# w3 through four staging slots, and the first half's last norm inside the second stage 1

## The chip, the cores and the metric

One Trainium2 chip, eight NeuronCores in two dies of four. All eight run the same program on different tokens and exchange nothing. The metric is the device time of the slowest core, in microseconds.

## The reference

The input x has 16384 rows of 1024 (float32). They form one sequence. With L a layer norm without weights (eps 1e-5):

```python
Q, K, V = x @ wq.T, x @ wk.T, x @ wv.T             # 64 columns each
energy = K.T @ V                                   # 64 x 64, over all tokens
x = L(x + sqrt(3 / 64) * (Q @ energy) @ wo.T)
h = silu(x @ w1.T * s1) * (x @ w2.T * s2)          # 4096 columns
h = gelu(h @ h1.T * sh1)                           # 4096 x 4096, exact gelu
h = gelu(h @ h2.T * sh2)                           # 4096 x 4096
y = L(x + h @ w3.T * s3)                           # back to 1024 columns
```

The weights w1, w2, h1, h2 and w3 hold -1, 0 and 1; s1 to s3 are one scale for each output column.

## The kernel before, in words

Each core reads all of x to form the 64 x 64 energy (the opening stage, some 210 us), and then works through its own 2048 tokens in two halves of 1024 (h = 0, 1). The order of every engine is written out by hand; engines meet at semaphores alone.

A half has four stages. *Stage 1* (L341 on TensorE, L632 on ScalarE, which the profile calls ACT, L916 on VectorE, DVE) makes silu(w1 x) * (w2 x) in 64 parts: part m is 16 matmuls of 512 columns; ACT does the SiLU of the part and DVE the product (L922), which raises s_hv. From part 3 on TensorE waits for the product of three parts before (L348), since three pairs of PSUM banks go round. The parts come two to a chunk of w12. Two *hidden* stages (L412) multiply by h1 and h2 with a seven-product scheme of block sums: 128 units for a half, each of 28 matmuls, with DVE's sums of weights and combinations of products. Then *last* (L435), the w3 stage: 512 matmuls for 8 tiles of 128 tokens. Tiles 0 to 3 go side by side, as the 16 chunks of w3 come in: chunks 0 and 1 first (32 matmuls), then chunk after chunk (16 matmuls each, L463 waits for its cast), and chunks 14 and 15 together at the end (L467), tile after tile. Tiles 4 to 7 then run from the finished weights, 64 matmuls each; each waits for the sum of the tile four before it (L474), whose PSUM it takes.

Weights are float32 in HBM and go in chunks of 1 MB (128 x 2048): chunks 0 to 31 of a half are w12, 32 to 95 h1, 96 to 159 h2, 160 to 175 w3; n counts them over both halves. The sync engine (SP) issues them in order, each after a wait that its slot is free (load_chunk, L261 to L275). A chunk lands in the staging tile WST, which has two slots (n % 2), and is cast to bfloat16: w12 and w3 by DVE (cast, L740), h1 and h2 by ACT (cast_unit, L623). The load of chunk n waits for the cast of chunk n - 2:

```python
ph, pc = (n - NS) // PER_HALF, (n - NS) % PER_HALF     # L266, NS = 2
```

The cast w12 and hidden weights lie in a ring WR (three units of 3584 bfloat16 columns); w3's lie elsewhere, in S, over block sums that are done by then. So WR lies idle from the last hidden product of a half (s_pr at 224 or 448) until DVE casts the next half's first chunk of w12. DVE casts chunks 160 to 162 within the last hidden unit group, then combines the last products (combine, L889), and casts 163 to 175 one by one as they land.

After its matmuls a tile is finished by *final*: DVE (L799) scales PSUM by s3 (L805), adds the residual and sums the row (L808), then forms mean, variance and factors from 128 x 1 columns (statistics L753, factors L763) and applies them (L813); ACT (L595) squares the row for the variance (L555), takes the root (L560; SiLU, root and GELU each need a table load on ACT when another was in use), and issues the store of y after DVE's application. In half 0 DVE does tiles 0 to 6, casts the next half's first three chunks, and then does *final* of tile 7; ACT does all eight in order; only then come the two engines to stage 1 of half 1. In half 1 tile 7 is done in two column halves (final_halves). The residual tiles and the scales s3 come by DMAs that ACT issues.

Of the kernel before, what the change touches and what calls it, by code (L numbers as in the profile page):

```python
# [47 lines left out]
PRODUCTS = ((6, 0), (0, 1), (5, -1), (1, 2), (3, 3), (4, -2), (2, 4))  # L48
J1, J3, J2, J4, J6, J5, J7 = range(7)
UNIT = 7 * 512  # L50

_CACHE = {}


def build():
# [25 lines left out]
    def sem(name):  # L81
        return EE(nc.semaphore(name))
# [108 lines left out]
        sem("s_rs"), sem("s_nmr"), sem("s_x1b"), sem("s_ln"), sem("s_tp"), sem("s_te"))  # L191
    s_lna, s_yl = sem("s_lna"), sem("s_yl")
    s_nmb, s_ssb = sem("s_nmb"), sem("s_ssb")
    s_wl, s_cast = sems("s_wl", NS), sem("s_cast")
    s_m1, s_sil, s_hv = sem("s_m1"), sem("s_sil"), sem("s_hv")


# [4 lines left out]
        sem("s_c"), sem("s_gel"))  # L202
    s_w3, s_s3 = sem("s_w3"), sem("s_s3")

    def wst(n):
        return WST[:, (n % NS) * CH:(n % NS + 1) * CH]

    def wr1(c):
        return WR[:, ((c + 3) % NB) * CH:((c + 3) % NB + 1) * CH]
# [29 lines left out]
    with nc.Block() as block:  # L239
# [9 lines left out]
        @block.sync  # L249
        def _(s_):  # L250
            def load_x(g):
                if g >= 4:
                    s_.wait_ge(s_xc, g - 3)
                if g < NG - 1:
                    s_.dma_start(out=xst(g), in_=xg[g]).then_inc(s_xl[g % 4], 16)
                else:
                    for i in range(4):
                        s_.dma_start(out=xst(g)[:, i * 1024:(i + 1) * 1024],
                                     in_=xg[g][:, i * 1024:(i + 1) * 1024]).then_inc(s_xe[i], 16)

            def load_chunk(n):  # L261
                h, c = n // PER_HALF, n % PER_HALF
                src = (w12[c] if c < 32 else h1[c - 32] if c < 96 else
                       h2[c - 96] if c < 160 else w3[c - 160])
                if n < NS:
                    s_.wait_ge(s_kc, 2)  # L266
                else:
                    ph, pc = (n - NS) // PER_HALF, (n - NS) % PER_HALF
                    if pc < 32:
                        s_.wait_ge(s_cast, 48 * ph + pc + 1)  # L270
                    elif pc < 160:
                        s_.wait_ge(s_wc, 128 * ph + pc - 31)
                    else:
                        s_.wait_ge(s_cast, 48 * ph + pc - 127)
                s_.dma_start(out=wst(n), in_=src).then_inc(s_wl[n % NS], 16)  # L275

            def load_xnat(t):
                s_.dma_start(out=xnat(t), in_=xn[t * 128:(t + 1) * 128, :]).then_inc(s_xn[t], 16)

            s_.dma_start(out=WST[:, 0:1536], in_=kqv).then_inc(s_kql, 16)  # L280
            load_x(0)
            s_.dma_start(out=WST[0:D, CH:CH + E], in_=wot).then_inc(s_wol, 16)
            for g in range(1, 4):
                load_x(g)
            s_.dma_start(out=SC[:], in_=scv).then_inc(s_scl, 16)
            for g in range(4, NG):
                load_x(g)
            for t in range(4):
                load_xnat(t)
            load_chunk(0)  # L290
            load_xnat(4)
            load_xnat(5)
            load_chunk(1)
            load_xnat(6)
            load_xnat(7)
            for n in range(NS, 2 * PER_HALF):
                load_chunk(n)
            s_.wait_ge(s_ln, 16)
            s_.dma_start(out=y[OWN - 128:OWN, 0:512],
                         in_=xz(23)[:, 0:512]).then_inc(s_xzs[2], 16)  # L300
            for u in range(21, 24):
                s_.wait_ge(s_xzs[u % 3], 16 * (u // 3 + 1))
            s_.wait_ge(s_yl, 16)
# [248 lines left out]
        def _(s):  # L552
# [69 lines left out]

            def cast_unit(h, n):  # L623
                c = PER_HALF * h + 32 + n
                s.wait_ge(s_wl[c % NS], 16 * (c // NS + 1))
                if n >= 3:
                    wait_unit(s, h, n - 3)
                else:
                    s.wait_ge(s_m1, chunk_done(h, (28, 30, 31)[n]))
                s.copy(wru(n, 0, 4), wst(c)).then_inc(s_wc, 1)  # L630

            def stage1(h):  # L632
                for m in range(64):
                    c, g = stage1_part(h, m)
                    oc = out_chunk(c)
                    M = 64 * h + m
                    if h == 0 and (m == 2 or m == 3):
                        put_first(2 * m)
                        put_first(2 * m + 1)
                    if h == 0 and 8 <= m < 40 and m % 4 == 3:  # L640
                        prep(8 + (m - 8) // 4)
                    s.wait_ge(s_m1, M + 1)
                    if M >= 2:
                        s.wait_ge(s_hv, M - 1)
                    s.activation(TS[:, (m % 2) * 512:(m % 2 + 1) * 512], pair(m)[:, 0:512],  # L645
                                 AF.Silu, bias=0.0, scale=SC[:, oc:oc + 1]).then_inc(s_sil, 1)
                    if h == 0 and 8 <= m < 40 and m % 4 == 0:
                        k = 8 + (m - 8) // 4
                        square(k, xz(k - 8), DUMP)
                        root(k)  # L650
                    if h == 0 and m % 4 == 1 and m // 4 < 8:
                        k = m // 4
                        s.wait_ge(s_sum, k + 1)
                        s.dma_start(out=x1s[k * 128:(k + 1) * 128, :],
                                    in_=xnat(k)).then_inc(s_xns, 16)
                    if m == 61:
                        cast_unit(h, 0)
                cast_unit(h, 1)
# [61 lines left out]
            for h in range(2):  # L720
                stage1(h)
                hidden(h, 0)
                hidden(h, 1)
                s.wait_ge(s_pr, 224 * (h + 1))
                s.dma_start(out=S3B, in_=s3v).then_inc(s_s3l, 16)
                load_xz(8 + 8 * h)
                load_xz(9 + 8 * h)
                for tile in range(8):
                    if h == 1 and tile == 7:
                        final_halves()  # L730
                        break
                    final(h, tile)
                    if h == 0 and tile == 0:
                        s.wait_ge(s_x1ts, 16)
                        s.dma_start(out=X1T, in_=x1t).then_inc(s_x1tl, 16)

        @block.vector
        def _(v):

            def cast(h, c):  # L740
                n = PER_HALF * h + c
                v.wait_ge(s_wl[n % NS], 16 * (n // NS + 1))
                if c >= 160:
                    wait_unit(v, h, 124 + (c - 160) // 5)
                    v.tensor_copy(w3b(c - 160), wst(n)).then_inc(s_cast, 1)  # L745
                    return
                if c >= NB:
                    v.wait_ge(s_m1, chunk_done(h, c - NB))
                elif h == 1:
                    v.wait_ge(s_pr, 224)  # L750
                v.tensor_copy(wr1(c), wst(n)).then_inc(s_cast, 1)  # L751
# [44 lines left out]

            def final(h, tile):  # L799
                k = 16 + 8 * h + tile  # L800
                u = 8 + 8 * h + tile
                a = 8 * h + tile
                ps = P[W3PAIR[tile % 4]]
                v.wait_ge(s_w3, a + 1)
                v.tensor_tensor(ps[:], ps[:], S3B, ALU.mult).then_inc(s_s3, 1)  # L805
                v.wait_ge(s_s3, a + 1)
                v.wait_ge(s_xzl[u % 3], 16 * (u // 3 + 1))
                v.scalar_tensor_tensor(xz(u), xz(u), RS[:, a:a + 1], ps[:], ALU.mult, ALU.add,  # L808
                                       accum_out=NM[:, k:k + 1]).then_inc(s_sum, 1)
                v.wait_ge(s_sum, k + 1)  # L810
                statistics(k, 1)
                factors(k, 1)
                v.tensor_scalar(xz(u), xz(u), RS[:, k:k + 1], NMR[:, k:k + 1], ALU.mult,  # L813
                                ALU.add).then_inc(s_ln, 1)
# [101 lines left out]
            def stage1(h):  # L916
                for m in range(64):
# [5 lines left out]
                        r0(oc // 16, g, oc % 16), pair(m)[:, 512:1024], SC[:, 32 + oc:33 + oc],  # L923
                        TS[:, (m % 2) * 512:(m % 2 + 1) * 512], ALU.mult,
                        ALU.mult).then_inc(s_hv, 1)
                    if h == 0 and m < 8:
                        if m == 0 or m >= 4 and m < 7:
                            cast(0, 3 if m == 0 else m)
                    elif g == 0 and c + 3 < 32:
                        cast(h, c + 3)  # L930
# [66 lines left out]
            for h in range(2):  # L997
# [4 lines left out]
                    cast(h, 160 + j)  # L1002
                v.wait_ge(s_s3l, 16 * (h + 1))
                for tile in range(7):
                    final(h, tile)
                if h == 0:
                    for c in range(3):
                        cast(1, c)
                    final(0, 7)
                else:  # L1010
                    final_halves()

# [54 lines left out]
```

## Time and profile before

| | us |
|---|---|
| three runs | 2814.83, 2489.17, 2673.21 |
| their median | 2673.21 |
| the profiled execution | 2491.35 |
| span of its slowest core (core 2), first to last instruction | 2489.8 |
| spans of the eight cores | 2475.8 to 2489.8 |

The profile shows one execution, with a trace of each core; unless another is named, rows are of core 2. Times are from the start of the core's span. PE is TensorE's matmul, PEld its weight load. In rows in order of time the first two columns are the start and the length in us of a group of equal instructions, and in brackets is the idle time of the engine before the group, with what ended it. The time of the profiled execution is 1.55 us above its span.

### The profile page before, as it was taken

To read this page: it belongs to the slowest core of one execution; us is meant where nothing else is said; L and a number is where in the kernel's file an instruction comes from. 1 tells how busy PE (TensorE), PEld (TensorE's weight loads), DVE (VectorE), ACT (ScalarE), POOL (GpSimd) and SP (SyncE) were. 2 spreads that over 40 slices of the span, in tenths; PEclk is the share of its full clock that TensorE was granted. 3 is DMA by queue.
4 is the path that set the end of the run, shared out by engine and by line. 5 is a ranking of instruction groups with operands and counts; after the bars stand their busy time and mean duration, and the time that the engine had idled before them with its cause. 6 is when DMAs were issued, how large, how long until landed. Compare 5 with 4: busy or idle time off the path is not lost.

```text
span 2489.8 us, 31793 instructions; the slowest of 8 cores (2475.8 to 2489.8 us)
## 1 busy us (share of the span) xinstructions
PE 2360.0 (95%) x11586; PEld 1118.9 (45%) x11586; DVE 1250.4 (50%) x2217; ACT 911.0 (37%) x940; POOL 0.7 (0%) x7
## 2 busy tenths in 40 slices
PE   5557999999999999999989999999999999999998
PEld 4554444444444444444434444444444444444443
DVE  3335565545455754545434454545454755544534
ACT  1004442344444444444301222344454444444401
POOL 0000000000000000000000000000000000000000
PEclk8667999999999999999999999999999999999999
DMA  9998765454545454454575444444545454444563
GB/s 319 341 343 276 227 226 194 152 180 158 187 173 182 159 179 169 170 186 157 202 258 172 167 152 153 152 170 169 186 155 184 162 178 181 172 172 167 193 238 119
DMA packets 66185, 478.18 MB, mean 192 GB/s; under 512 B 7344, under 2 KB 7472, under 8 KB 16752
## 3 DMA queue, kind: packets, MB, share of 16 engines
q1 hardware_dynamic: 57392, 441.80, 50.8%
q10 hardware_dynamic: 8640, 34.34, 4.1%
q8 instruction: 95, 1.56, 0.3%
q14 instruction: 58, 0.48, 0.1%
HBM read 457.24 MB, written 18.87 MB: 191 GB/s over the span
## 4 chain that ended last, share of the span: by engine, by line
PE 81%; DMA 11%; DVE 5%; issue 1%; ACT 1%; SPq 0%; DVEq 0%; ACTq 0%
PE P L425 58%; PE P L361 17%; DMA R<-xg 7%; PE P L437 5%; DMA WST<-w 3%; DVE S L848 2%; DVE S L745 1%; DVE S L974 1%; DVE T L848 1%; DVE WR L848 1%; ACT WR L630 0%; DVE P L848 0%; DMA WST<-h 0%; DVE R L794 0%; DVE S L774 0%
## 5 line engine op out<-in xcount | busy, mean ns | idle before, releaser
L425 PE MATMUL P<-S,WR 128*128 128x512 bf16 x5120 | 1189.8, 379 | 4.1 <-DVE WR L848 2.2
L848 DVE TENSOR_TENSOR WR<-WR 128x512 bf16<-128x512 bf16 (+1 forms) x1024 | 434.4, 486 | 683.3 <-ACT WR L630 682.4
L425 PEld LDWEIGHTS P<-S,WR 128*128 128x128 bf16 x5120 | 500.4, 98 | 610.0 <-issue 7.7
L630 ACT CAST WR<-WST 128x2048 bf16<-128x2048 f32 x256 | 484.4, 1896 | 519.2 <-PE P L425 401.2
L425 PE MATMUL P<-R,WR 128*128 128x512 bf16 x2048 | 525.6, 379 | 1.1 <-ACT R L663 1.1
L361 PE MATMUL P<-R,WR 128*128 128x512 bf16 x2048 | 447.0, 380 | 5.3 <-ACT R L566 2.4
L361 PEld LDWEIGHTS P<-R,WR 128*128 128x128 bf16 x2048 | 199.4, 98 | 248.0 <-issue 11.8
L425 PEld LDWEIGHTS P<-R,WR 128*128 128x128 bf16 x2048 | 200.2, 98 | 243.3 <-issue 2.1
L663 ACT ACTIVATE R<-P,SC 128x512 bf16<-128x512 f32 x256 | 169.9, 687 | 300.5 <-DVE P L848 300.5
L437 PE MATMUL P<-S,R 128*128 128x512 bf16 x1024 | 225.1, 382 | 9.5 <-DVE S L745 9.5
L645 ACT ACTIVATE T<-P,SC 128x512 f32<-128x512 f32 x128 | 86.9, 687 | 278.0 <-PE P L361 277.5
L922 DVE SCALAR_TENSOR_TENSOR R<-P,SC,T 128x512 bf16<-128x512 f32 x128 | 95.8, 749 | 184.3 <-ACT T L645 184.3
L506 PE MATMUL P<-S 128*128 128x128 bf16 x992 | 100.2, 292 | 91.9 <-DVE S L974 91.9
L437 PEld LDWEIGHTS P<-S,R 128*128 128x128 bf16 x1024 | 100.6, 99 | 133.6 <-issue 15.8
L506 PEld LDWEIGHTS P<-S 128*128 128x128 bf16 x992 | 93.8, 137 | 95.0 <-issue 95.0
L848 DVE TENSOR_TENSOR T<-T,P 128x512 f32<-128x512 f32 x192 | 131.1, 683 | 9.8 <-PE P L425 3.5
L974 DVE CAST S<-R 128x4096 bf16<-128x4096 f32 x31 | 71.1, 2294 | 127.2 <-DMA R<-xg 123.5
L848 DVE TENSOR_TENSOR P<-T,P 128x512 f32<-128x512 f32 x192 | 127.3, 694 | 13.7 <-DVE T L848 0.5
L848 DVE TENSOR_TENSOR S<-R 128x512 bf16<-128x512 bf16 (+1 forms) x200 | 102.1, 577 | 0.0
L555 ACT ACTIVATE R<-R 128x1024 bf16<-128x1024 f32 x15 | 15.8, 1057 | 194.8 <-DVE R L808 194.8
L751 DVE CAST WR<-WST 128x2048 bf16<-128x2048 f32 x64 | 77.8, 1218 | 10.9 <-DMA WST<-w 10.7
L745 DVE CAST S<-WST 128x2048 bf16<-128x2048 f32 x32 | 39.1, 1226 | 81.4 <-DMA WST<-w 81.4
(71 smaller groups left out, 445.8 us busy)
## 6 DMA issues: line engine op xcount, KB each, us to landing
WST<-h SPq DMA_DIRECT2D x256, 1024.0 KB, 5.8
WST<-w SPq DMA_DIRECT2D x96, 1024.0 KB, 6.0
R<-xg SPq DMA_DIRECT2D x31, 2048.0 KB, 22.5
R<-x1s ACTq DMA_DIRECT2D x16, 512.0 KB, 4.4
y<-R ACTq DMA_DIRECT2D x15, 512.0 KB, 2.9
S<-xn SPq DMA_DIRECT2D x8, 512.0 KB, 21.7
R<-xn ACTq DMA_DIRECT2D x8, 512.0 KB, 5.8
x1s<-S ACTq DMA_DIRECT2D x8, 512.0 KB, 5.8
```

What stands on the lines that cost most here:

```text
L361: mm = t.matmul(ps[:, w * 512:(w + 1) * 512], W[:, w * 1024 + e * 128:w * 1024 + (e + 1) * 128], X1T[:, e * HALF + g * 512:e * HALF + g * ...
L425: mm = t.matmul(bank(pi, j), wru(n, b)[:, i * 128:(i + 1) * 128], operand(st, f, 4 * u + i), start=(u == 0 and i == 0), stop=(u == 3 and i ...
L437: return t.matmul(P[W3PAIR[tile % 4]][:, e * 512:(e + 1) * 512], r0(ic // 16, tile // 4, ic % 16)[:, (tile % 4) * 128: (tile % 4 + 1) * 12 ...
L506: mm = t.matmul(kvp(g)[:, i * 128:(i + 1) * 128], xbf(g, c * 512 + i * 128, c * 512 + i * 128 + 128), KQVB[:, c * 192:c * 192 + 128], star ...
L630: s.copy(wru(n, 0, 4), wst(c)).then_inc(s_wc, 1)
L645: s.activation(TS[:, (m % 2) * 512:(m % 2 + 1) * 512], pair(m)[:, 0:512], AF.Silu, bias=0.0, scale=SC[:, oc:oc + 1]).then_inc(s_sil, 1)
L663: s.activation(dst, b, AF.Gelu, bias=0.0, scale=SC[:, 64 + 32 * st + oc:65 + 32 * st + oc]).then_inc(s_gel, 1)
L745: v.tensor_copy(w3b(c - 160), wst(n)).then_inc(s_cast, 1)
L751: v.tensor_copy(wr1(c), wst(n)).then_inc(s_cast, 1)
L848: return v.tensor_tensor(out, a, b, op)
L922: v.scalar_tensor_tensor(r0(oc // 16, g, oc % 16), pair(m)[:, 512:1024], SC[:, 32 + oc:33 + oc], TS[:, (m % 2) * 512:(m % 2 + 1) * 512], A ...
L974: v.tensor_copy(xbf(g, 0, 4096), xst(g)).then_inc(s_xc, 1)
```

## The change

Two edits.

The first gives w3 four staging slots. A function slot_of names the slot of every chunk: chunks up to 164 keep the two slots of WST in turn, chunks 165 and 166 go to slots 2 and 3, and from there slots 1, 0, 2, 3 are used in turn. Slots 2 and 3 are the first 4096 float32 columns of WR. The load of 165 and of 166 waits for the last hidden product of the half (s_pr); any other load waits for the cast of the chunk that was in its slot before. Waits on a slot's loads go by tables of that order (SLOT, BEFORE, LOADS).

The second splits DVE's *final* into final_sum (scaling, residual, row sum) and final_norm (statistics, factors, application). For tile 7 of half 0 only the sum stays where it was. The norm, on ACT and on DVE, comes after part 3 of the second half's stage 1: on ACT behind the SiLU of that part, on DVE behind its product.

The diff, without its blank lines:

```diff
--- before.py
+++ after.py
@@ -48,6 +48,20 @@
 PRODUCTS = ((6, 0), (0, 1), (5, -1), (1, 2), (3, 3), (4, -2), (2, 4))
 J1, J3, J2, J4, J6, J5, J7 = range(7)
 UNIT = 7 * 512
+def slot_of(c):
+    j = c - 160
+    return c % 2 if j < 5 else (2, 3, 1, 0)[(j - 5) % 4]
+SLOT = [slot_of(n % PER_HALF) for n in range(2 * PER_HALF)]
+BEFORE = [max([p for p in range(n) if SLOT[p] == SLOT[n]], default=-1)
+          for n in range(2 * PER_HALF)]
+LOADS = [SLOT[:n + 1].count(SLOT[n]) for n in range(2 * PER_HALF)]
 _CACHE = {}
@@ -191,7 +205,7 @@
         sem("s_rs"), sem("s_nmr"), sem("s_x1b"), sem("s_ln"), sem("s_tp"), sem("s_te"))
     s_lna, s_yl = sem("s_lna"), sem("s_yl")
     s_nmb, s_ssb = sem("s_nmb"), sem("s_ssb")
-    s_wl, s_cast = sems("s_wl", NS), sem("s_cast")
+    s_wl, s_cast = sems("s_wl", 4), sem("s_cast")
     s_m1, s_sil, s_hv = sem("s_m1"), sem("s_sil"), sem("s_hv")
@@ -202,8 +216,11 @@
         sem("s_c"), sem("s_gel"))
     s_w3, s_s3 = sem("s_w3"), sem("s_s3")
+    WRF = WR[:].bitcast(F32)
     def wst(n):
-        return WST[:, (n % NS) * CH:(n % NS + 1) * CH]
+        i = SLOT[n]
+        return WST[:, i * CH:(i + 1) * CH] if i < 2 else WRF[:, (i - 2) * CH:(i - 1) * CH]
     def wr1(c):
         return WR[:, ((c + 3) % NB) * CH:((c + 3) % NB + 1) * CH]
@@ -264,15 +281,17 @@
                        h2[c - 96] if c < 160 else w3[c - 160])
                 if n < NS:
                     s_.wait_ge(s_kc, 2)
+                elif c == 165 or c == 166:
+                    s_.wait_ge(s_pr, 224 * (h + 1))
                 else:
-                    ph, pc = (n - NS) // PER_HALF, (n - NS) % PER_HALF
+                    ph, pc = BEFORE[n] // PER_HALF, BEFORE[n] % PER_HALF
                     if pc < 32:
                         s_.wait_ge(s_cast, 48 * ph + pc + 1)
                     elif pc < 160:
                         s_.wait_ge(s_wc, 128 * ph + pc - 31)
                     else:
                         s_.wait_ge(s_cast, 48 * ph + pc - 127)
-                s_.dma_start(out=wst(n), in_=src).then_inc(s_wl[n % NS], 16)
+                s_.dma_start(out=wst(n), in_=src).then_inc(s_wl[SLOT[n]], 16)
             def load_xnat(t):
                 s_.dma_start(out=xnat(t), in_=xn[t * 128:(t + 1) * 128, :]).then_inc(s_xn[t], 16)
@@ -622,7 +641,7 @@
             def cast_unit(h, n):
                 c = PER_HALF * h + 32 + n
-                s.wait_ge(s_wl[c % NS], 16 * (c // NS + 1))
+                s.wait_ge(s_wl[SLOT[c]], 16 * LOADS[c])
                 if n >= 3:
                     wait_unit(s, h, n - 3)
                 else:
@@ -644,6 +663,8 @@
                         s.wait_ge(s_hv, M - 1)
                     s.activation(TS[:, (m % 2) * 512:(m % 2 + 1) * 512], pair(m)[:, 0:512],
                                  AF.Silu, bias=0.0, scale=SC[:, oc:oc + 1]).then_inc(s_sil, 1)
+                    if h == 1 and m == 3:
+                        final(0, 7)
                     if h == 0 and 8 <= m < 40 and m % 4 == 0:
                         k = 8 + (m - 8) // 4
                         square(k, xz(k - 8), DUMP)
@@ -726,8 +747,9 @@
                 load_xz(8 + 8 * h)
                 load_xz(9 + 8 * h)
                 for tile in range(8):
-                    if h == 1 and tile == 7:
-                        final_halves()
+                    if tile == 7:
+                        if h == 1:
+                            final_halves()
                         break
                     final(h, tile)
                     if h == 0 and tile == 0:
@@ -739,7 +761,7 @@
             def cast(h, c):
                 n = PER_HALF * h + c
-                v.wait_ge(s_wl[n % NS], 16 * (n // NS + 1))
+                v.wait_ge(s_wl[SLOT[n]], 16 * LOADS[n])
                 if c >= 160:
                     wait_unit(v, h, 124 + (c - 160) // 5)
                     v.tensor_copy(w3b(c - 160), wst(n)).then_inc(s_cast, 1)
@@ -796,7 +818,7 @@
-            def final(h, tile):
+            def final_sum(h, tile):
                 k = 16 + 8 * h + tile
                 u = 8 + 8 * h + tile
                 a = 8 * h + tile
@@ -808,6 +830,10 @@
                 v.scalar_tensor_tensor(xz(u), xz(u), RS[:, a:a + 1], ps[:], ALU.mult, ALU.add,
                                        accum_out=NM[:, k:k + 1]).then_inc(s_sum, 1)
                 v.wait_ge(s_sum, k + 1)
+            def final_norm(h, tile):
+                k = 16 + 8 * h + tile
+                u = 8 + 8 * h + tile
                 statistics(k, 1)
                 factors(k, 1)
                 v.tensor_scalar(xz(u), xz(u), RS[:, k:k + 1], NMR[:, k:k + 1], ALU.mult,
@@ -923,6 +949,8 @@
                         r0(oc // 16, g, oc % 16), pair(m)[:, 512:1024], SC[:, 32 + oc:33 + oc],
                         TS[:, (m % 2) * 512:(m % 2 + 1) * 512], ALU.mult,
                         ALU.mult).then_inc(s_hv, 1)
+                    if h == 1 and m == 3:
+                        final_norm(0, 7)
                     if h == 0 and m < 8:
                         if m == 0 or m >= 4 and m < 7:
                             cast(0, 3 if m == 0 else m)
@@ -1002,11 +1030,12 @@
                     cast(h, 160 + j)
                 v.wait_ge(s_s3l, 16 * (h + 1))
                 for tile in range(7):
-                    final(h, tile)
+                    final_sum(h, tile)
+                    final_norm(h, tile)
                 if h == 0:
                     for c in range(3):
                         cast(1, c)
-                    final(0, 7)
+                    final_sum(0, 7)
                 else:
                     final_halves()
```

## Rows read from the trace of the kernel before

**Rows 1.** The page, its first part: busy us, share of span, instructions.

```profile
PE 2360.0 (95%) x11586; PEld 1118.9 (45%) x11586; DVE 1250.4 (50%) x2217; ACT 911.0 (37%) x940; POOL 0.7 (0%) x7
```

**Rows 2.** Spans and mean granted TensorE clock of the cores.

```profile
core 0: 2480.1 us, clock 0.972
...
core 2: 2489.8 us, clock 0.970
```

**Rows 3.** TensorE on core 2, first w3 stage and start of stage 1 after it.

```profile
1246.18 24.34 PE L437 MATMUL P<-S,R 128*128 128x512 bf16 x112
...
1280.23 13.97 PE L437 MATMUL P<-S,R 128*128 128x512 bf16 x64 [1.96 <-DVE S L745]
...
1303.04 65.23 PE L437 MATMUL P<-S,R 128*128 128x512 bf16 x288 [4.82 <-DVE S L745]
1368.11 10.52 PE L361 MATMUL P<-R,WR 128*128 128x512 bf16 x48
1381.07 19.10 PE L361 MATMUL P<-R,WR 128*128 128x512 bf16 x81 [2.44 <-DVE R L922]
```

**Rows 4.** TensorE on core 7, second w3 stage, in order of time.

```profile
2362.18 110.67 PE L437 MATMUL P<-S,R 128*128 128x512 bf16 x512
```

**Rows 5.** TensorE on core 0, both w3 stages (a few matmul records are missing).

```profile
1246.60 31.39 PE L437 MATMUL P<-S,R 128*128 128x512 bf16 x141
...
1362.85 37.50 PE L361 MATMUL P<-R,WR 128*128 128x512 bf16 x170
...
2360.25 48.51 PE L437 MATMUL P<-S,R 128*128 128x512 bf16 x220
2409.98 62.32 PE L437 MATMUL P<-S,R 128*128 128x512 bf16 x282 [1.22 <-DVE S L745]
```

**Rows 6.** TensorE on core 2, second w3 stage, in order of time.

```profile
2369.58 48.51 PE L437 MATMUL P<-S,R 128*128 128x512 bf16 x224
2419.68 62.32 PE L437 MATMUL P<-S,R 128*128 128x512 bf16 x288 [1.59 <-DVE S L745]
```

**Rows 7.** VectorE's casts of w3 in the first half: 163 and 164, 165, 175.

```profile
1248.92 2.35 DVE L745 CAST S<-WST 128x2048 bf16<-128x2048 f32 x2
1261.98 1.23 DVE L745 CAST S<-WST 128x2048 bf16<-128x2048 f32 x1 [10.71 <-DMA WST<-w]
...
1301.66 1.23 DVE L745 CAST S<-WST 128x2048 bf16<-128x2048 f32 x1 [3.92 <-DMA WST<-w]
```

**Rows 8.** Stretches of core 2: length, engines' busy us, granted clock, DMA share, GB/s.

```profile
5.00:185.00 180.00, 103.16 (x1000) 91.73 (x1000) 63.72 (x30) 19.09 (x32) 0.00 (x0) 0.71 1.00 339
1264.00:1303.00 39.00, 31.17 (x143) 13.48 (x140) 12.27 (x10) 0.00 (x0) 0.00 (x0) 0.99 0.79 268
1303.00:1313.00 10.00, 9.96 (x33) 3.97 (x34) 3.01 (x6) 2.73 (x4) 0.00 (x0) 0.70 0.33 110
2388.00:2420.00 32.00, 30.41 (x142) 13.66 (x141) 11.10 (x10) 0.00 (x0) 0.00 (x0) 1.00 0.80 287
```

**Rows 9.** VectorE and ScalarE at tile 7 and the second stage 1.

```profile
1371.41 1.23 DVE L805 TENSOR_TENSOR P<-P,S 128x1024 f32<-128x1024 f32 x1
...
1374.19 1.06 ACT L555 ACTIVATE R<-R 128x1024 bf16<-128x1024 f32 x1 [14.96 <-DVE R L808]
...
1378.08 1.28 ACT L645 ACT_TABLE_LOAD   x1 [2.02 <-DVE R L813]
1379.37 1.26 ACT L645 ACTIVATE T<-P,SC 128x512 f32<-128x512 f32 x2
1380.17 0.75 DVE L922 SCALAR_TENSOR_TENSOR R<-P,SC,T 128x512 bf16<-128x512 f32 x1 [2.66 <-ACT T L645]
```

**Rows 10.** The staging tile, second w3 stage: durations ns and us to landing, min/median/max.

```profile
L745 DVE CAST S<-WST x16: 1219/1226/1228, 2357.3 to 2418.3; 128x2048 bf16<-128x2048 f32 x16
...
DMA to landing us min/median/max: 4.7/6.0/11.9
```

**Rows 11.** Instructions by line: busy us, mean ns, idle before.

```profile
L560 ACT ACT_TABLE_LOAD x10 | 12.8, 1283 | 4.4 <-DVE VAR L759 4.4
```

## The prediction

> **What bounds the kernel now.** I read the page's shares first, then the spans of the cores, then TensorE's instructions in order of time around the two w3 stages, then VectorE's, then the stretches with their DMA share. TensorE is busy 95% of the span on core 2 [rows 1], so an edit is worth only what it gives back in TensorE's own timeline. Core 2 sets the time with 2489.8 us and core 0 ends at 2480.1 [rows 2]: a gain on core 2 counts only down to the next core.
>
> On core 2 the first w3 stage starts at 1246.18 and stage 1 of the second half at 1368.11: 121.93 us for 512 matmuls [rows 3]. Core 7 runs the same 512 in the second half without a wait in 110.67 [rows 4]. So 11.26 us are lost, and the rows say how: four waits on VectorE's casts, of 1.96 and 4.82 us the longest two, and behind the last of them 288 matmuls in 65.23 us [rows 3] where they take 62.32 elsewhere [rows 5, 6], 2.91 more. The granted clock there has a mean of 0.70 over ten microseconds, a part of them at the lower level of 1.2 GHz; in the dense stretch of the second half it is 1.00, the 2.4 GHz level [rows 8].
>
> Why do the casts come late? After casts 163 and 164 VectorE waits 10.71 us for chunk 165, and from there casts 165 to 175 (the first at 1261.98, the last at 1301.66, eleven in all) come every 3.97 us [rows 7], while TensorE uses up a chunk, 16 matmuls, in 16 x 110.67 / 512 = 3.46. With two slots a load is issued only when a cast has freed one. The DMA engines are busy 0.79 of the stretch 1264 to 1303, at 268 GB/s, and 1.00 in the opening stage, at 339 GB/s [rows 8]; 268 / 0.79 is 339 again. So the slots, not the memory, set the pace.
>
> In the second half core 2 waits 1.59 us once: from 2369.58 to 2482.00 are 112.42 us [rows 6], 1.75 too many.
>
> The third loss lies where stage 1 of the second half begins. TensorE does parts 0 to 2 (48 matmuls, 10.52 us) and then waits 2.44 us for VectorE's first product [rows 3]. That product sits behind the whole norm of tile 7: scaling at 1371.41, square at 1374.19, table load for SiLU at 1378.08, SiLU at 1379.37, product at 1380.17 [rows 9]. From the start of stage 1 to the next w3 stage core 2 takes 2369.58 - 1368.11 = 1001.47 [rows 3, 6], core 0, which doesn't wait there, 2360.25 - 1362.85 = 997.40 [rows 5]: 4.07 lost, of which some 1.6 is again the clock behind the wait.
>
> **The change, part by part.** *Four slots.* Chunks 160 to 164 keep their slots and waits. 165 and 166 go to the idle ring and wait only for the last hidden product, so they are issued at about 1246.2; today 165 waits for cast 163 (1248.92 and 1.2 more [rows 7]). 167 and 168 follow on casts 163 and 164; from there each load waits for the previous cast of its slot, four chunks back or nearly so. On SP nothing is queued behind 165's new wait but later w3 chunks and the next half's first weights, whose own waits end later. No instruction is added on VectorE or TensorE; some casts read another tile.
>
> What must move after 1246.2 until the last cast: 11 chunks of 1.049 MB, the scales and two residual tiles from ACT's queue (1.57 MB), at most 0.3 MB of chunk 164: 13.4 MB. A load of 1 MB takes at least 4.7 us to land [rows 10], of which 1.049 MB at 339 GB/s are 3.1; 1.6 lie around the data, I take 2. At 339 GB/s: 39.5 + 2 + cast 1.23, so the last cast ends at 1246.2 + 42.7 = 1288.9. TensorE needs it after 14 x 16 = 224 matmuls, at 1246.18 + 224 x 0.2162 = 1294.6. That leaves 5.7 us, and no wait. The first new chunk is needed after 80 matmuls, at 1263.5, and should be cast by 1255. The other bound is the rate seen with two slots: at 268 GB/s the 13.4 MB take 50.0 us, the last cast ends at 1299.4, TensorE waits 4.8 us, and with the 2.91 of clock that is 7.7. The point between is 13.4 MB in 48.4 - 3.2 = 45.2 us, 296 GB/s. I take 339, the row of a full queue, since rate over share gives it too. In the second half, at its two-slot rate of 287 [rows 8], 46.7 + 3.2 = 49.9 us stand against 48.4, 1.5 late; at 339 nothing. A load is issued no later than today, so a loss by waits is excluded; one by slower casts too, since all 16 of the stage take 1219 to 1228 ns beside whatever traffic [rows 10].
>
> Late next in the stage is tile 4, which may start only when tile 0's sum is done. In the second half, with a short wait before it, this costs nothing: the 288 matmuls run through in 62.32 [rows 6].
>
> *The norm of tile 7.* Off the path before the first product go its statistics, factors, application, square, root and store. Let X be the end of tile 7 on TensorE (1368.11). The scaling and sum still wait for cast 2 and end near X + 6.0 (before the square at 1374.19 [rows 9]). SiLU may start at X + 3.5 with its table load, so the first product ends near X + 6.9; TensorE needs it at X + 10.5. No wait, with 3.6 us to spare: all 4.07 us go on core 2.
>
> The norm returns at part 3, where every instruction counts. SiLU 3 ends at about X + 14.6; from the square to the SiLU table load are 1378.08 - 1374.19 = 3.89 us [rows 9], with no root table load in them since that table was in place. Now it comes on top (1.28 [rows 11]), then the SiLU load, 1.28. So SiLU 4 starts at X + 14.6 + 3.89 + 2.56 = X + 21.1, where it could have started at X + 17.4, and its product ends 1.55 later (1379.37 to 1380.92 [rows 9]), at X + 22.6. TensorE needs it before part 7, at 7 x 3.46 = X + 24.2, 1.6 us on. Products 5 and 6 follow behind one cast each and end before X + 26, needed at X + 27.7 and later. So the cost is zero; without that cover it is what the chain is longer than 1.6 us, and some clock. It cannot gain.
>
> The Trainium skill, "ScalarE: Activation LUTs", section "What ACT_TABLE_LOAD costs", puts a drain of about 1.38 us on top of each load of 1.283. By it the two loads of part 3 would take 2.8 us more, TensorE would wait about 1.2 us there, and the time would be about 2476. The trace doesn't bear it out: load at 1378.08, SiLU at 1379.37 [rows 9], with nothing between.
>
> **Sum.** Core 2: 11.26 + 4.07 + 1.75 = 17.1, to 2472.7 us. Core 0 by the same working: 1362.85 - 1246.60 - 110.67 = 5.58 and 2409.98 + 62.32 - 2360.25 - 110.67 = 1.38 [rows 5], together 7.0, to 2473.1, so it is core 0 that sets the end. Span 2473.1; the profiled execution takes 2491.35 for a span of 2489.8, 1.55 around it: **2474.7 us**, 16.7 (0.7%) less. The runs shown have a median of 2673.21, 7% above the profiled execution, and a lowest of 2489.17, 0.1% below it; my figure belongs beside the lowest. As a ratio it is 0.993.
>
> **Rivals.** *The memory is the next bound.* All cores come into the stage at about one time and ask for more together than two slots let them. For it: the 268 and 287 GB/s seen there. Against it: the shares beside them. It decides below 296 GB/s; at the rates of today 7.7 + 1.5 come back: 2484.
>
> *The norm at part 3 becomes the wait.* If the chain is 3 us longer than my sum, part 7 waits 1.4 us, and with the 1.6 of clock that followed a wait of 2.44 it is 3: 2478. For it: a margin of only 1.6. Against it: all its durations are rows.
>
> *The change doesn't do what it says.* If loads still follow the casts in twos, as SP issues in order, or another core is held by something I haven't seen, the time stays at 2491. Against it: 165 and 166 wait for a product that ends before cast 163.
>
> *Slower: the clock.* With no gaps left on any core the granted clock could fall within the w3 stages. Place: two stages of 110.67 us. Price: at 0.70, the mean of a stretch that lies partly at the lower level [rows 8], each takes 158.1, 95 us more in all: 2570. From a mean of 221.3 / (221.3 + 16.7) = 0.93 on it decides. Against it: 1.00 in dense stretches, with all eight cores at the same work [rows 8]. The Trainium skill, "TensorE: Matmul & The Clock Gate", Part 1, speaks against the change here: with three or more dense cores on a die it expects 13/16 of the clock. By that the stages would take 272 us instead of 221, and the time would be 2526; the trace, with 1.00, disagrees.
>
> **How the numbers follow.** Both losses go, as forecast: 0.70; memory 0.14; norm 0.08; no effect 0.05; clock 0.03. 2484 and 2478 lie within the range, and 2491 at its end; below the forecast I allow 10 us, for single executions differ by some microseconds (2489.17 and 2491.35) and a core may have lost more than I counted: 2464 to 2492. A measurement of this kernel can tell about 2% from no change, so 2441 or 2541. Nothing but the clock reaches the upper one; the lower would take three times all the waits found. Faster 0.03, within 0.93, slower 0.04.
>
> **What would show it.** Right: no wait of w3's matmuls on casts, and the 512 in about 110.7 us on every core in both halves; chunk 165 cast before 1256; a DMA share of 0.9 or more from 1250 to 1285; the first product of the second half right behind the sum of tile 7; part 3 begun without a wait; spans of the cores closer together. Wrong: a wait on the last cast (memory), a wait before part 7 (norm), a granted clock under 1.00 in w3 without a wait before it (clock), a core that keeps its end though its waits are gone.

## The result and the profile after

The changed kernel takes 2475.35 us (median of 6 runs). Against the kernel before, the ratio is 0.9939 with a 95% interval of [0.9922, 0.9957]. Some executions of either kernel ran with the cores of one die at a lower granted clock (2886.79 us is one of the changed kernel's six, with cores 4 to 7 at a mean of 0.82 to 0.83, and the median of before, 2582.99 over 6 runs now, is raised by such), so the ratio is taken over the others, and medians are not compared. The other five runs of the changed kernel lie between 2474.80 and 2475.67.

The profiled execution took 2475.61 us, its slowest core is core 3, and rows of after are core 3's unless said. The spans of the cores, which were 14 us apart, are 4 apart:

```profile
core 3: 2474.1 us, clock 0.969
core 4: 2470.2 us, clock 0.971
```

TensorE in order of time, first the w3 stage and the stage 1 behind it, then the second w3 stage. Where [rows 3] have four groups broken by waits there is one group of 512 matmuls, and stage 1 runs on from its first part:

```profile
1247.63 110.67 PE L456 MATMUL P<-S,R 128*128 128x512 bf16 x512
1358.14 42.03 PE L380 MATMUL P<-R,WR 128*128 128x512 bf16 x194
...
2355.57 110.67 PE L456 MATMUL P<-S,R 128*128 128x512 bf16 x512
```

All sixteen w3 stages of the eight cores have this length, 110.67 us. From the stage's start to the end of the span every core now takes 1226.4 to 1226.8 us; what still tells the cores apart is when they get there (1243.80 to 1247.63).

VectorE's casts of w3 (L767) beside [rows 7]: 163 and 164, then 165 to 167, 169, 170 and 175. R, S and WR are tiles; a cast out of WR is one of the new slots:

```profile
1250.37 2.36 DVE L767 CAST S<-WST 128x2048 bf16<-128x2048 f32 x2
1255.21 1.23 DVE L767 CAST S<-WR 128x2048 bf16<-128x2048 f32 x1 [2.49 <-DMA WR<-w]
1259.27 1.23 DVE L767 CAST S<-WR 128x2048 bf16<-128x2048 f32 x1 [2.83 <-DMA WR<-w]
1264.15 1.23 DVE L767 CAST S<-WST 128x2048 bf16<-128x2048 f32 x1 [3.65 <-DMA WST<-w]
...
1273.49 1.23 DVE L767 CAST S<-WR 128x2048 bf16<-128x2048 f32 x1 [2.96 <-DMA WR<-w]
1276.17 1.23 DVE L767 CAST S<-WR 128x2048 bf16<-128x2048 f32 x1 [1.46 <-DMA WR<-w]
...
1291.12 1.23 DVE L767 CAST S<-WST 128x2048 bf16<-128x2048 f32 x1 [1.23 <-DMA WST<-w]
```

The wait for chunk 165 went from 10.71 to 2.49 us, and the last cast ends 1292.35 - 1247.63 = 44.7 us after the start of the stage, where TensorE needs it at 48.4. Over the eight cores it ends 43.6 to 46.1 us after the start, latest on core 0 (1292.03 - 1245.95), so the least cover is 2.3 us. On core 2 before it was 1302.89 - 1246.18 = 56.7. The stretch of that stage, columns as in [rows 8] (after the engines' busy time: granted clock, DMA share, GB/s):

```profile
1250.00:1285.00 35.00, 35.00 (x164) 15.90 (x163) 12.54 (x11) 1.24 (x2) 0.00 (x0) 1.00 1.01 327
```

The DMA engines are full where they were busy 0.79; on all eight cores their share in this stretch is 0.99 to 1.01, and before it was 0.77 to 0.86. Last the norm of tile 7, VectorE and ScalarE in order of time, beside [rows 9]:

```profile
1361.89 1.28 ACT L664 ACT_TABLE_LOAD   x1 [12.62 <-PE P L380]
1362.11 1.28 DVE L830 SCALAR_TENSOR_TENSOR R<-R,RS,P 128x1024 f32<-128x1024 f32 x1 [0.18 <-DVE P L827]
1363.19 0.69 ACT L664 ACTIVATE T<-P,SC 128x512 f32<-128x512 f32 x1
...
1363.99 0.75 DVE L948 SCALAR_TENSOR_TENSOR R<-P,SC,T 128x512 bf16<-128x512 f32 x1 [0.59 <-ACT T L664]
...
1372.86 1.05 ACT L574 ACTIVATE R<-R 128x1024 bf16<-128x1024 f32 x1
...
1374.41 1.28 ACT L579 ACT_TABLE_LOAD   x1 [0.42 <-DVE VAR L781]
...
1378.02 1.28 ACT L664 ACT_TABLE_LOAD   x1 [2.01 <-DVE R L839]
1379.32 1.27 ACT L664 ACTIVATE T<-P,SC 128x512 f32<-128x512 f32 x2
1380.12 0.75 DVE L948 SCALAR_TENSOR_TENSOR R<-P,SC,T 128x512 bf16<-128x512 f32 x1 [2.66 <-ACT T L664]
```

The first product now ends at 1364.74, 6.6 us behind the end of tile 7 (1358.14), where it was 12.8 on core 2. The norm sits between SiLU 3 and SiLU 4 (1379.32), and the product of part 4 ends at 1380.87, 22.7 us behind tile 7. TensorE needs it at 24.2 and does not wait.

### The profile page after: what moved, and what is told of

Same layout as the page of the kernel before. It is cut to its first block, busy times and chain, and to the rows that moved or that the text cites. A ratio compares the mean times of both kernels' runs of the same rounds, so it can differ in the third digit from the quotient of the medians.

```text
span 2474.1 us, 31795 instructions; the slowest of 8 cores (2470.2 to 2474.1 us)
## 1 busy us (share of the span) xinstructions
PE 2355.2 (95%) x11586; PEld 1118.6 (45%) x11586; DVE 1250.4 (51%) x2217; ACT 915.0 (37%) x942; POOL 0.7 (0%) x7
## 4 chain that ended last, share of the span: by engine, by line
PE 86%; DMA 7%; DVE 5%; ACT 1%; issue 1%; DVEq 0%; SPq 0%; ACTq 0%
PE P L444 59%; PE P L380 17%; PE P L456 9%; DMA R<-xg 7%; DVE S L874 2%; DVE S L1002 1%; DVE WR L874 1%; ACT WR L649 0%; DVE T L874 0%; DVE R L816 0%; DVE S L796 0%; DVE P L874 0%; PE P L328 0%; PE P L348 0%; ACT R L585 0%
## 5 line engine op out<-in xcount | busy, mean ns | idle before, releaser
L715 ACT CAST S<-P 128x512 bf16<-128x512 f32 x32 | 18.8, 587 | 166.6 <-PE P L525 158.2
```

The source lines that it names most:

```text
L715: s.copy(kvb(g, 0, 512), kvp(g)).then_inc(s_kve, 1)
```

## The experiments

Seven kernels were run. The first two were timed against the kernel before; the times of the other five are those of one profiled execution each. They did not all run on one chip, and the end of the program wanders with the arrival of the cores at the w3 stage, so the main readings are waits and lengths of stages within one execution.

**One edit at a time.** In the first, tile 7 keeps its norm where it was:

```diff
-                    if h == 1 and m == 3:
-                        final(0, 7)
...
-                    if tile == 7:
-                        if h == 1:
-                            final_halves()
+                    if h == 1 and tile == 7:
+                        final_halves()
                         break
...
-                    if h == 1 and m == 3:
-                        final_norm(0, 7)
...
                     final_sum(0, 7)
+                    final_norm(0, 7)
```

> The four slots alone; the norm of tile 7 stays before stage 1. Theory (two separate losses): both w3 stages take 110.7 us for 512 matmuls on every core, without a wait on a cast; at the second half's stage 1 the first product is again behind the norm, so TensorE waits 0 to 2.4 us there, by how late a core's cast 2 is, and some 1.6 us of clock on a core that waits over 2. Slowest core 2474 to 2478, time 2476 to 2479. Rival (the norm carries most of the gain): 2484 or more.

Measured: 2477.28 us, ratio to before 0.9951 [0.9936, 0.9967]. Both w3 stages are free of waits on all cores (110.67; 110.78 once). Part 3 waits on six cores, 0.60 to 1.95 us, longest on core 3:

```profile
1246.42 110.67 PE L456 MATMUL P<-S,R 128*128 128x512 bf16 x512
1356.93 10.52 PE L380 MATMUL P<-R,WR 128*128 128x512 bf16 x48
1369.40 35.77 PE L380 MATMUL P<-R,WR 128*128 128x512 bf16 x165 [1.95 <-DVE R L945]
```

The second moves the norm and leaves w3 two slots:

```diff
-    return c % 2 if j < 5 else (2, 3, 1, 0)[(j - 5) % 4]
+    return c % 2
...
-                elif c == 165 or c == 166:
-                    s_.wait_ge(s_pr, 224 * (h + 1))
```

> The moved norm alone; w3 through two slots. Theory: the w3 stages lose as before, 1 to 11 us on a core in the first and 0 to 8 in the second, casts 165 to 175 come 3.4 to 4.0 us apart; no wait before part 3 of the second stage 1; slowest core 2482 to 2487, time 2483 to 2489. Rival (the norm carries most of the gain): 2478 or less.

Measured: 2488.64 us, ratio 0.9994 [0.9983, 1.0005], no change that can be told. No core waits before part 3. The slowest core, 6, loses all of it in w3:

```profile
1246.02 24.34 PE L454 MATMUL P<-S,R 128*128 128x512 bf16 x109
1271.26 10.52 PE L454 MATMUL P<-S,R 128*128 128x512 bf16 x47 [0.90 <-DVE S L765]
1282.15 13.97 PE L454 MATMUL P<-S,R 128*128 128x512 bf16 x63 [0.38 <-DVE S L765]
1301.52 64.56 PE L454 MATMUL P<-S,R 128*128 128x512 bf16 x282 [5.39 <-DVE S L765]
1365.91 34.26 PE L378 MATMUL P<-R,WR 128*128 128x512 bf16 x155
...
2363.33 45.17 PE L454 MATMUL P<-S,R 128*128 128x512 bf16 x204
...
2415.32 64.01 PE L454 MATMUL P<-S,R 128*128 128x512 bf16 x282 [2.75 <-DVE S L765]
```

1365.91 - 1246.02 = 119.89, 9.2 over 110.67; 2363.33 - 1365.91 = 997.42, nothing; 2415.32 + 64.01 - 2363.33 = 116.00, 5.3 over. The two losses are separate, as the theory had it, and the rival that the norm carries the gain fell. The two ratios multiply to 0.9945, against 0.9939 for both edits together: the gains add, as near as these runs can tell. The norm's edit alone is lost in the spread of its own ten runs, 2486.40 to 2490.28. Over the four slots it can be told: 2475.35 against 2477.28, and from the start of w3 to the end the six cores that wait at part 3 without it take 1227.2 to 1228.6 us, the other two 1226.4 and 1226.5, where the changed kernel's eight take 1226.4 to 1226.8.

**Early start or loads under way?** The first edit does two things: chunks 165 and 166 start before VectorE's combination is through, and up to four loads are under way. Each was taken away alone. First the early start:

```diff
                 elif c == 165 or c == 166:
                     s_.wait_ge(s_pr, 224 * (h + 1))
+                    s_.wait_ge(s_cast, 48 * h + c - 129)
```

> Four slots, but chunks 165 and 166 wait for casts 163 and 164 too, as with two slots; so four loads under way, begun some 4 to 5 us later. Theory (the number of loads under way is what counts): the last cast ends by 49 us after the start of the stage where TensorE needs it at 48.4: waits of 0 to 1 us a stage, time 2475 to 2478. Rival (the early start is what counts, the memory sets the pace either way): waits of 2 to 8 us come back, 2480 to 2486.

Measured: 2476.19 us. Two cores wait in the first w3 stage, core 3 for 0.24 + 0.48 us and core 7 for 0.65, and none in the second. Core 3's casts start as late as before and still end only half a microsecond too late, 1295.05 - 1245.80 = 49.3 us after the start of the stage, since they come 3.17 us apart ((1293.82 - 1262.10) / 10):

```profile
1262.10 1.23 DVE L768 CAST S<-WR 128x2048 bf16<-128x2048 f32 x1 [10.62 <-DMA WR<-w]
...
1293.82 1.23 DVE L768 CAST S<-WST 128x2048 bf16<-128x2048 f32 x1 [1.82 <-DMA WST<-w]
```

Then the number of loads, with the early start and all four slots kept:

```diff
                     s_.wait_ge(s_pr, 224 * (h + 1))
+                elif c > 166:
+                    s_.wait_ge(s_cast, 48 * h + c - 129)
```

> Chunks 165 and 166 start early, in their new slots, but from 167 on each load waits for the cast of two chunks before, so that two loads are under way. Theory (the number of loads under way is what counts): casts 3.4 to 4.0 us apart, the last one ending 47 to 53 us after the start of the stage, waits of up to 4 us and up to 3 of clock on some cores; time 2477 to 2483. Rival (the early start is what counts): no waits in w3, 2475.

Measured: 2481.57 us. Six cores wait before the last chunks in the first stage, 0.94 to 3.29 us, four in the second. On the slowest, core 5, casts 165 to 175 come 4.27 us apart (3.94 to 4.33 over the cores in the first stage, more than the 3.4 to 4.0 expected), at a DMA share of 0.92 (0.87 to 0.92 over the cores). Core 5's waits in the two stages and its casts in the first:

```profile
1298.06 62.32 PE L458 MATMUL P<-S,R 128*128 128x512 bf16 x288 [3.29 <-DVE S L769]
...
2408.11 64.01 PE L458 MATMUL P<-S,R 128*128 128x512 bf16 x288 [1.98 <-DVE S L769]
```

```profile
1253.95 1.23 DVE L769 CAST S<-WR 128x2048 bf16<-128x2048 f32 x1 [2.60 <-DMA WR<-w]
...
1296.69 1.23 DVE L769 CAST S<-WST 128x2048 bf16<-128x2048 f32 x1 [3.61 <-DMA WST<-w]
```

```profile
1250.00:1285.00 35.00, 35.00 (x164) 15.87 (x163) 11.16 (x10) 0.00 (x0) 0.00 (x0) 1.00 0.92 290
```

With neither (the norm alone) 2488.6, early start alone 2481.6, loads alone 2476.2, both 2475.4: the gains of 7.0 and 12.4 us overlap, because either makes up some of the same lateness. From the start of the first w3 stage to that of stage 1, the longest core takes 119.9 us with neither, 114.0 with the early start alone, 111.7 with the loads alone and 110.5 with both. The number of loads is the larger, and the rival that the start is what counts fell; the start still is worth something by itself.

**How many loads?** With three slots, only chunk 165 starting early:

```diff
-    return c % 2 if j < 5 else (2, 3, 1, 0)[(j - 5) % 4]
+    return c % 2 if j < 5 else (2, 1, 0)[(j - 5) % 3]
...
-                elif c == 165 or c == 166:
+                elif c == 165:
```

> The changed kernel with three slots for w3, the third in the idle ring; only chunk 165 starts at the last hidden product, and up to three loads are under way. Theory (the pace follows the number of loads under way until the DMA engines are full; two gave a share of 0.80 to 0.92, four 1.00): share 0.95 to 1.00, the last cast 45 to 48 us after the start of the stage, so no wait on most cores and up to 1 us on some: 2475 to 2477. Rival (the fourth slot is needed): waits of 1 to 3 us on the slower cores, 2478 to 2481.

Measured: 2476.00 us, no wait in any w3 stage, and the DMA engines as full as with four slots (core 7, the slowest; 0.99 to 1.00 over the cores):

```profile
1250.00:1285.00 35.00, 35.00 (x164) 15.87 (x163) 12.91 (x12) 1.29 (x2) 0.00 (x0) 1.00 0.99 322
```

The last cast there ends at 1293.09 - 1248.01 = 45.1 us, and at 43.8 to 46.1 in all sixteen stages. So the fourth slot wasn't needed.

**How near is the memory?** The stage now runs at the pace of full DMA engines. Four further loads of 0.5 MB into an idle part of the ring, one after the other on ACT's queue:

```diff
+    s_dum = sem("s_dum")
...
                 load_xz(9 + 8 * h)
+                for i in range(4):
+                    s.dma_start(out=WRF[:, 4096:5120], in_=s3v).then_inc(s_dum, 16)
+                    s.wait_ge(s_dum, 16 * (4 * h + i + 1))
```

> The changed kernel, with four further loads of 0.5 MB on ACT's queue at the start of each w3 stage, one after the other, into an idle part of the ring; nothing waits for them but ACT, which is idle there. Theory (the loads run at the memory's pace, and the last cast has 3.7 us to spare on the slowest core): 2.1 MB at some 330 GB/s put the last cast 6 us later, 51 us after the start of the stage against 48.4, so TensorE waits 1 to 3 us on the slower cores and loses up to 1.6 of clock: time 2477 to 2483. Rival (the pace is still set by slots and casts, so further traffic fits in beside): no wait in w3, 2475.

Measured: 2478.75 us. Five cores wait for the last cast in the first stage, 0.25 to 1.65 us, two in the second, 0.45 and 0.47. Core 5, the slowest:

```profile
1249.13 48.51 PE L457 MATMUL P<-S,R 128*128 128x512 bf16 x224
1299.12 62.32 PE L457 MATMUL P<-S,R 128*128 128x512 bf16 x288 [1.48 <-DVE S L771]
```

Its last cast ends at 1298.98, 49.9 us after the stage's start; in the changed kernel core 5 needs 1292.03 - 1247.27 = 44.8. Two more megabytes cost 5.1 us there (2.5 to 5.2 over the cores in the first stage), the cover of 3.7 is used up, and the rest comes out as a wait. The rival, that traffic fits in beside, fell.

**How near is the moved norm?** Three more squares of the same tile on ACT ahead of it, their results unused:

```diff
+    s_dum = sem("s_dum")
...
                     if h == 1 and m == 3:
+                        for i in range(3):
+                            s.activation(DUMP, xz(15), AF.Square, bias=0.0,
+                                         scale=1.0).then_inc(s_dum, 1)
+                            s.wait_ge(s_dum, i + 1)
                         final(0, 7)
```

> The changed kernel, with three squares of the same tile, one after the other, put on ACT between SiLU 3 and the norm of tile 7 in the second stage 1: some 3.5 us more in that chain, nothing on DVE or TensorE; their results are not used. Theory (the product of part 4 has 1.5 us to spare before part 7): TensorE waits about 2 us once, before part 7, and loses 0 to 1.6 of clock: 2477 to 2479. Rival (the chain has more cover than I summed): no wait, 2475.

Measured: 2476.81 us, just under the range expected. The norm's square begins 3.5 us later behind SiLU 3 (1375.35 where the three begin at 1371.86), and all eight cores wait 2.02 to 2.04 us before part 7. Core 0:

```profile
1371.86 3.35 ACT L669 ACTIVATE T<-R 128x1024 bf16<-128x1024 f32 x3
...
1375.35 1.06 ACT L575 ACTIVATE R<-R 128x1024 bf16<-128x1024 f32 x1
...
1383.52 6.85 PE L381 MATMUL P<-R,WR 128*128 128x512 bf16 x30 [2.04 <-DVE R L953]
```

1.5 of cover and 2.0 of wait are 3.5, the length of what was put in: the margin was as summed. From the start of w3 to the end, seven cores take 1.8 to 2.3 us more than in the changed kernel and one, core 6, 4.1.

## Why the prediction was right, and where it was off

*The sum.* Forecast 2474.7 us and a ratio of 0.993; measured 2475.35 and 0.9939, a gain of some 15 us where the sum had 16.7. That the time came out to 0.6 us is in part luck: of the two cores worked out, core 2 ends at 2471.3 (2472.7 forecast) and core 0 at 2472.7 (2473.1), but core 3, which was not worked out, ends last at 2474.1, and the arrival of the cores at w3 alone ranges over 3.8 us. The figure set beside the lowest run of before (2489.17) is the gain that there is, 0.6%; set beside the median of the runs shown, 2673.21, it would say 7%, which the change does not do.

*Slots, not memory, set the pace.* Right. Two loads under way leave the engines idle, three or four fill them. One of its reasons was weaker than it looked: rate over share is not a constant. 268 / 0.79 gives 339, but the row of the second half gives 287 / 0.80 = 359, and two loads with the early start 290 / 0.92 = 315. That the stage would be 110.7 us on every core in both halves came out in all sixteen stages. The two kinds of loss show apart, in the two experiments that keep one of them each.

*The last cast.* This term was mis-sized. "At 339 GB/s: 39.5 + 2 + cast 1.23" put its end 42.7 us behind the start; it was 44.7. The engines were full, as forecast. But more was moved than the sum has: from the start of the stage to the start of the last cast, 1247.63 to 1291.12, core 3 had 328 GB/s, which makes 14.3 MB against 13.4, and over the cores it was 13.9 to 14.9 MB at 324 to 338 GB/s. Part of the excess is the next half's first chunk, 176, which the sum left out: SP issues its load at 1283.74, behind cast 172, which frees its slot, and it lands at 1293.4, only 2.4 us after the last w3 chunk (issued at 1280.30, landed 10.7 later). The rate of 339 was not quite reached either, but it does not decide alone: core 2 had 338 and its last cast ended 45.4 us after the start. How the 2.0 us divide between amount and rate is open. Of the 5.7 us that I counted as spare, 3.7 were there on core 3 and 2.3 on core 0; no wait came of it, so the time was not touched. With 296 GB/s as the point between, the memory rival was nearer than its 0.14 looked, though its own mechanism, the two-slot rate persisting, did not happen.

*The norm.* Right in each step: first product at 6.6 us (6.9 forecast), SiLU 4 at 21.2 (21.1), its product at 22.7 (22.6), cover 1.5 (1.6). The two table loads on that chain show no drain behind them: load at 1378.02, SiLU at 1379.32; load at 1374.41, root at 1375.71. So the figure that the Trainium skill, "ScalarE: Activation LUTs", section "What ACT_TABLE_LOAD costs", adds to each load is not seen here either.

*Which core ends last.* "It is core 0 that sets the end" was wrong as a claim on a core, harmless in the number: the losses by casts and by cast 2 fall on other cores in each execution (core 2 before, 6 with the norm alone, 5 with two loads), and once they are gone the order is that of arrival.

*What a measurement tells.* This is the step that failed: "A measurement of this kernel can tell about 2% from no change". It put the noise at some 50 us, three times the gain of 16.7 that the sum gave, and so the outcome was forecast as no change (within 0.93, faster 0.03). No row was given for the 2%. The five runs of the changed kernel named above spread over 0.9 us, the interval of the ratio is 0.35% wide, and the gain of 0.6% stands clear of it: the kernel is faster. The outcome lay within 2%, as 0.93 said, but it is a change and not a tie. The mechanism of the sum was right; what it made of its own figure was not.

*Rivals.* The granted clock stayed 1.00 in the w3 stage without gaps on every core, so the price of a lower level was not paid, and what the Trainium skill, "TensorE: Matmul & The Clock Gate", Part 1, expects of three dense cores on a die does not show in the profiled executions. The loads no longer followed the casts in twos (165 and 166 were issued one right after the other from 1247.87), and the norm at part 3 became no wait. The 1.6 us of clock that this rival added to its wait was no fixed price: behind the wait of some 2 us that the longer norm made, one core of eight lost 2 us more.

## What to carry to other kernels

Before more buffers are added to a stage that streams weights, look at its DMA share. Here it was 0.77 to 0.92 with two loads under way and 0.99 to 1.01 with three or four begun early: loads under way were short and not memory, and one further slot was enough. The GB/s divided by the share is only a rough guide to the rate of a full queue (315 to 359 here, where full queues had 322 to 349). A tile that is idle only in that stage can give the slots. Count every load that shares the queue, also those of the next stage. And a small gain can be lost in the scatter that a larger loss brings: try the edits together as well as apart, and compare cores by the length of a stage, which in the changed kernel was repeatable to 0.1 us, when the end of the program wanders by several.

## What was not expected of the hardware

Full DMA engines don't move at one rate: at shares of 0.99 to 1.01, the same 35 us stretch had 326 to 341 GB/s over the cores of one execution, 322 to 333 with three slots and 323 to 349 with the late start; the opening had 335 to 339. A share of 1.00 thus didn't give the rate to better than some 8%.

The clock behind a short wait did not follow the wait's length. With the longer norm all eight cores waited 2.02 to 2.04 us. Seven lost nothing beyond the wait, at a granted clock of 1.00 from 1380 to 1392; core 6 lost 2 us more, at a mean of 0.86, so partly at the lower level of 1.2 GHz. With two loads, core 5 waited 3.29 us in the first w3 stage and its 288 matmuls then took the usual 62.32; in the second it waited 1.98 and they took 64.01, at a clock of 0.69 from 2410 to 2414. What decides between the two is not shown.
